# First-layer expert products with W1 in three float32r products, in a two-layer attention and mixture-of-experts kernel

## The chip, the cores and the metric

The kernel runs on one core of a Trainium2 chip. The metric is device microseconds of one execution, as the median of several runs.

## The reference, cut to what matters

`x` is 8 batches of 512 tokens of width 256. Two layers follow each other; each adds an attention part and a mixture-of-experts part to `x`. The change lies in the first layer, whose two parts are

```python
def _L0_attn_ref(xn, ...):               # 16 heads of 16, per batch
    attn = softmax(q @ k.T * Dh ** -0.5)
    std_out = attn @ v
    ...                                  # a gated "flow" term is added
    return (0.6 * std_out + 0.4 * flow) @ Wo

def _L0_ffn_ref(xn, Wr, W1, W2):         # 8 experts, each token goes to its best one
    xe = xn[dispatch]                    # 512 rows of width 256 for each expert
    h = maximum(xe @ W1[e], 0.0)         # W1[e] is 256 x 1024
    ye = h @ W2[e]                       # W2[e] is 1024 x 256
    ...                                  # scaled by the router's probability and put back
```

## The kernel before, in words

`phase_attention0_experts0` computes the first layer's attention and experts together, at 140 to 955 us of the span. Each engine has its own program; they meet only at semaphores. The work is cut into 8 passes `b` (one per batch) of 16 units `u` each. A unit holds one step of the attention of batch `b` (4 heads, 128 keys), and in addition the shares that `shares(b, u)` lists: products of the next batch, and of expert `b + 1`. The last pass has no next batch. Ahead of the first pass stands a run of shares for batch 0 and expert 0 (`b = -1`), in three groups: projections and the transposes `x`, then the `h` shares, then the `y` shares.

The shares that matter here: `q`, `k` (projections, split into a high and a low part, stored by DMA and loaded back stacked), `x` (transposes of the gathered expert rows `xe`, two of them, copied to `xeT`), `h` (eight products with W1, one for each 128 columns of F, L957), `y` (four products with W2, L964), `v`, `g`, `f`, `O`, `w` (the attention's value, gate, flow and output steps). All of them write to one of two PSUM banks in turn (`WB`); a share on TensorE waits until the bank's reader, two shares before, has freed it (`freed`). ScalarE reads `x` (L844), `h` (L847), `v`, `g` and `y`; both ScalarE and VectorE read `q` and `k` (high part L834, low part L1032).

TensorE's order within unit `u` is written out by hand: the first pair of score products for the next unit, the first maximum step, the shares of the unit, the second pair of score products, the second maximum step, and the value products (L922).

```python
for g, s in steps[0:1]:
    maxima(g, s)
for kind, n in todo:
    share(kind, b, n)
if t < LAST:
    scores(t + 1, 1)
for g, s in steps[1:2]:
    maxima(g, s)
values(t)
```

A maximum step writes two score products into the two banks of `MX` (L909), and VectorE reduces them (L1025). `MX` exists once, so every step on TensorE waits for the reduction of the step before (`max_taken`). VectorE's order within a unit is: reduction of the first step, the shares, `open_gates` (units 4 to 7), reduction of the second step. ScalarE's order is: two exponentials, a copy of `AV` in every fourth unit, the shares, two exponentials (L825).

GpSimd's queue loads the experts (`load_expert`): four gathers into `xe` once the `x` shares of the expert before are done, W1 as one 1 MB load once the last `h` share has read the old one, W2 once the last `y` share has. At the end 32 gathers bring the experts' rows back into the space of `W1`, `W2` and `hT` (`back`). The value products take the stationary operand `V` with 32 columns for each head, of which 16 are values, one is 1.0 and the others are filled by a memset (L787).

Of the kernel before, what the change touches and what calls it, by code (L numbers as in the profile page):

```python
# [9 lines left out]
ALU = mybir.AluOpType  # L10
# [582 lines left out]
def phase_attention0_experts0(nc, T, G):  # L593
# [50 lines left out]
    with ExitStack() as ctx:  # L644
# [3 lines left out]
        def sem(name):  # L648
            return G["signals"].take(nc, "a0_" + name)

        Wq, Wk, Wv, Wo, Wg, nbg = (G[n] for n in ("Wq", "Wk", "Wv", "Wo", "Wg", "nbg"))
        W1 = sb("W1", [P, C, F])
        W2 = sb("W2", [P, FT, D])
        xe = sb("xe", [P, J, D])
        xeT = sb("xeT", [P, C, N])
        hT = sb("hT", [P, FT, N])
        ysb = sb("ysb", [P, J, D])
        xnTb = sb("xnTb", [P, C, N])
# [2 lines left out]
        parts = sb("parts", [P, 2, 2, C, N], F32R)  # L661
        Qs = sb("Qs", [HALF + R + 2, RING, 2, N], F32R)
        Ks = sb("Ks", [P, RING, 2, N], F32R)
        V = sb("V", [P, 2, J, H, 32])
        nm = sb("nm", [P, 2, 2, 2 * J])
        nmp = sb("nmp", [QH * J, 2, P], F32R)
        gx = sb("gx", [P, C, N])
# [3 lines left out]
        rec = sb("rec", [P, 2, J * QH])  # L671
        stats = sb("stats2", [P, 8, 6])
        O = sb("O", [P, J, D])
        comb = sb("comb", [P, C, N])

        flat = [W1[:, :, :].rearrange("p c n -> p (c n)"), W2[:, :, :].rearrange("p c n -> p (c n)"),
                hT[:, :, :].rearrange("p c n -> p (c n)")]
        back = [f[:, k:k + D] for f in flat for k in range(0, f.shape[1], D)]
        assert len(back) >= NT
# [12 lines left out]
        y_out, x_added, v2_step = sem("y_out"), sem("x_added"), sem("v2_step")  # L692
        gathered = [sem(f"gathered0_{g}") for g in range(4)]
        x_var_ready, x_rstd_ready = sem("x_var_ready"), sem("x_rstd_ready")
        NSTACK = 16 * 4 * len(PRODUCTS)

        def bank(w):
# [13 lines left out]
        with nc.Block() as block:  # L711
# [72 lines left out]

            @block.gpsimd
            def _(pool):
                nc.gpsimd.memset(V[:, :, :, :, DH:32], 1.0).then_inc(vones_ready, 1)  # L787

                def load_expert(e):
                    if e:  # L790
                        wait_filled(pool, place["x", e - 2, 1])
                    for j in range(J):
                        nc.gpsimd.indirect_dma_start(
                            out=xe[:, j, :], out_offset=None, in_=T["xe"],
                            in_offset=bass.IndirectOffsetOnAxis(ap=G["rows_of"][:, e * J + j:e * J + j + 1], axis=0),
                            bounds_check=B * N - 1, oob_is_err=False).then_inc(xe_in, 16)
                    if e:
                        wait_filled(pool, place["h", e - 2, FT - 1])
                    nc.gpsimd.dma_start(W1[:, :, :], T["W1"][e].rearrange("(c p) n -> p c n", p=P)).then_inc(W1_in, 16)
                    if e:  # L800
                        wait_filled(pool, place["y", e - 2, J - 1])
                    nc.gpsimd.dma_start(W2[:, :, :], T["W2"][e].rearrange("(c p) n -> p c n", p=P)).then_inc(W2_in, 16)

                for e in range(B):
                    load_expert(e)
                pool.wait_ge(y_out, 16 * B)
                for t in range(NT):
                    nc.gpsimd.indirect_dma_start(
                        out=back[t], out_offset=None, in_=T["ye"],
                        in_offset=bass.IndirectOffsetOnAxis(ap=take0[:, t:t + 1], axis=0),  # L810
                        bounds_check=B * N - 1, oob_is_err=False).then_inc(gathered[t * 4 // NT], 16)
                pool.wait_ge(x_var_ready, 1)
                ts = slice(0, NT - J)
                nc.gpsimd.tensor_tensor(G["x_rstd"][:, ts], G["x_var"][:, ts], G["mhalf"][:, ts], ALU.pow).then_inc(x_rstd_ready, 1)

            @block.scalar
            def _(act):
# [9 lines left out]
                def share(kind, b, n):  # L827
                    w = place[kind, b, n]
                    if kind in ("q", "k"):
                        way = 0 if kind == "q" else 1  # L830
                        wait_filled(act, w)
                        if b >= 0:
                            act.wait_ge(parts_out, 64 * (b + 1))
                        A(parts[:, way, 0, n, :], bank(w), ACT.Copy, scale=(DH ** -0.5, 1.0)[way]).then_inc(high_ready, 1)  # L834
                    elif kind == "v":
                        wait_filled(act, w)
                        A(V[:, (b + 1) % 2, 2 * n:2 * n + 2, :, 0:DH], bank(w).rearrange("p (j h d) -> p j h d", j=2, d=DH),
                          ACT.Copy).then_inc(freed[w % 2], 1)
                    elif kind == "g":
                        wait_filled(act, w)  # L840
                        A(gx[:, n, :], bank(w), ACT.Exp, scale=-1.0, bias=nbg[:, n:n + 1]).then_inc(freed[w % 2], 1)
                    elif kind == "x":
                        wait_filled(act, w)
                        A(xeT[:, n, :], bank(w), ACT.Copy).then_inc(freed[w % 2], 1)  # L844
                    elif kind == "h":
                        wait_filled(act, w)
                        A(hT[:, n, :], bank(w), ACT.Relu).then_inc(freed[w % 2], 1)  # L847
                    elif kind == "y":
                        wait_filled(act, w)
                        if n == 0 and b >= 0:  # L850
                            act.wait_ge(y_out, 16 * (b + 1))
                        A(ysb[:, n, :], bank(w)[:, 0:D], ACT.Copy).then_inc(freed[w % 2], 1)
                        if n == J - 1:
                            wait_freed(act, place["y", b, J - 2])
                            wait_freed(act, w)
                            act.dma_start(T["ye"][(b + 1) * N:(b + 2) * N, :].rearrange("(j p) d -> p j d", p=P), ysb[:, :, :]).then_inc(y_out, 16)

                def copy_values(g):
                    act.wait_ge(av_done, 4 * g + 4)
# [6 lines left out]
                for u in range(3):  # L866
                    for kind, n in shares(-1, u):
                        share(kind, -1, n)
                exps(0, 0)
                exps(0, 1)  # L870
                for t in range(LAST + 1):
# [5 lines left out]
                        copy_values(t // 4 - 1)  # L877
                    for kind, n in todo:
                        share(kind, b, n)
                    if t < LAST:  # L880
                        exps(t + 1, 1)
                copy_values(B * NG - 1)
# [3 lines left out]
            def _(pe):  # L886
# [25 lines left out]
                def values(t):  # L912
# [2 lines left out]
                    pe.wait_ge(e_done, 4 * t + 4)  # L915
                    if c == 0 and g:
                        pe.wait_ge(ot_copied, g)
                    if c == 0 and hg == 0:
                        wait_freed(pe, place["v", b - 1, 0])
                        wait_freed(pe, place["v", b - 1, 1])  # L920
                    for q in range(QH):
                        mm = M(AV[32 * q:32 * q + 32, :], V[:, b % 2, c, hg * QH + q, :], PT[:, t % 2, q, :],  # L922
                               start=(c == 0), stop=(c == J - 1))
                    mm.then_inc(av_done, 1)

                def share(kind, b, n):
# [19 lines left out]
                    elif kind == "x":  # L946
                        if n == 0:
                            pe.wait_ge(xe_in, 16 * J * (b + 2))
                        for j in range(J):
                            mm = nc.tensor.transpose(out[:, j * P:(j + 1) * P], xe[:, j, n * P:(n + 1) * P], ident[:, :])  # L950
                    elif kind == "h":
                        if n == 0:
                            pe.wait_ge(W1_in, 16 * (b + 2))
                            wait_freed(pe, place["x", b, 0])
                            wait_freed(pe, place["x", b, 1])
                        for c in range(C):
                            mm = M(out, W1[:, c, n * P:(n + 1) * P], xeT[:, c, :], start=(c == 0), stop=(c == C - 1))  # L957
                    elif kind == "y":
                        if n == 0:
                            pe.wait_ge(W2_in, 16 * (b + 2))  # L960
# [58 lines left out]
            def _(ve):  # L1019
# [7 lines left out]
                def share(kind, b, n):  # L1027
                    w = place[kind, b, n]
                    if kind == "q" or kind == "k":
                        way = 0 if kind == "q" else 1  # L1030
                        ve.wait_ge(high_ready, 4 * (b + 1) + 2 * way + n + 1)
                        v.scalar_tensor_tensor(out=parts[:, way, 1, n, :], in0=bank(w), scalar=(DH ** -0.5, 1.0)[way],  # L1032
                                               in1=parts[:, way, 0, n, :].bitcast(F32), op0=ALU.mult, op1=ALU.subtract).then_inc(freed[w % 2], 1)
                    elif kind == "f":
                        wait_filled(ve, w)
                        ve.wait_ge(gates_open, 4 * (2 * (b + 1) + n + 1))
# [22 lines left out]
                    elif kind == "O":  # L1059
                        wait_filled(ve, w)  # L1060
                        wait_freed(ve, place["f", b - 2, n])
                        v.scalar_tensor_tensor(out=comb[:, n, :], in0=bank(w), scalar=0.6, in1=fl[:, (b - 1) % 2, n, :],
                                               op0=ALU.mult, op1=ALU.add).then_inc(freed[w % 2], 1)
                    elif kind == "w":
# [28 lines left out]
                def variances(ts):  # L1093
                    v.tensor_scalar(G["x_var"][:, ts], G["x_moments"][:, ts, 1], 1e-5, None, ALU.add).then_inc(x_var_ready, 1)

                v.memset(Ks[:, :, :, :].bitcast(F32), 1.0).then_inc(ones_ready, 1)
                for kind, n in shares(-1, 0):
                    if kind == "f":
                        open_gates(-1, 2 * n)
                        open_gates(-1, 2 * n + 1)  # L1100
                    share(kind, -1, n)
                for n in range(2 * J):
                    take_maxima(0, n)
                for n, (kind, m) in enumerate(shares(-1, 2)):
# [3 lines left out]
                for t in range(LAST + 1):  # L1108
# [5 lines left out]
                        share(kind, b, n)  # L1114
                    if b + 1 < B:
                        open_gates(b, u - 4)
                    for g, s in steps[1:2]:
                        take_maxima(g, s)
                    if b == B - 1 and u in (7, 9, 11):
# [1168 lines left out]
```

## Time and profile before

| | |
|---|---|
| median of 3 runs (lowest to highest) | 2196.06 us (2192.38 to 2201.72) |
| time of the profiled execution | 2191.35 us |
| its span, first to last instruction | 2189.6 us |
| TensorE busy in the span | 1985.2 us (91%) |
| VectorE, ScalarE, GpSimd busy | 1300.2 us (59%), 775.5 us (35%), 408.0 us (19%) |
| mean granted clock of TensorE | 0.941 of full speed |
| products with W1 (L957) | 256 records, 123.6 us busy |
| value products (L922) | 1024 records, 143.1 us busy |
| reductions of the maxima (L1025) | 256, 312.8 us busy |

A float32 product of 512 columns appears as two matmul records, a float32r product as one. Records of TensorE overlap, as a product is issued before the one ahead has ended; what a product costs in a stream is therefore read from start to start, not from its duration. In a row of the timeline the first number is the start, the second the time to the end of the group of instructions merged in it; a bracket gives the idle time of that engine just before, and what ended it. A row without a bracket started with no idle time worth listing before it.

### The profile page before, as it was taken

To read this page: it belongs to the slowest core of one execution; us is meant where nothing else is said; L and a number is where in the kernel's file an instruction comes from. 1 tells how busy PE (TensorE), PEld (TensorE's weight loads), DVE (VectorE), ACT (ScalarE), POOL (GpSimd) and SP (SyncE) were. 2 spreads that over 40 slices of the span, in tenths; PEclk is the share of its full clock that TensorE was granted. 3 is DMA by queue.
4 is the path that set the end of the run, shared out by engine and by line. 5 is a ranking of instruction groups with operands and counts; after the bars stand their busy time and mean duration, and the time that the engine had idled before them with its cause. 6 is when DMAs were issued, how large, how long until landed. Compare 5 with 4: busy or idle time off the path is not lost. (4 is left out here: it accounts for less than half of the span.)

```text
span 2189.6 us, 27852 instructions
## 1 busy us (share of the span) xinstructions
PE 1985.2 (91%) x8864; PEld 1110.2 (51%) x8864; DVE 1300.2 (59%) x3992; ACT 775.5 (35%) x1403; POOL 408.0 (19%) x381
## 2 busy tenths in 40 slices
PE   5978999999999999875599999996899999999997
PEld 5734344444444444345355566663346556555556
DVE  5544655656465655663788887772455655555453
ACT  4112544445444444521233333332122332332322
POOL 2120000000001000621422221111222312321321
PEclk9788999999999999955699999997999999999998
DMA  8362332323334231337211111112001001011010
GB/s 256 105 190 74 99 107 63 110 82 98 91 93 127 74 97 30 100 111 276 68 44 44 44 44 49 44 45 93 15 6 44 20 25 44 20 32 32 20 39 29
DMA packets 108525, 163.40 MB, mean 75 GB/s; under 512 B 21240, under 2 KB 69464, under 8 KB 108264
## 3 DMA queue, kind: packets, MB, share of 16 engines
q1 hardware_dynamic: 90264, 114.63, 16.6%
q0 software_dynamic: 13904, 42.87, 6.5%
q10 hardware_dynamic: 4224, 4.19, 0.7%
q8 instruction: 75, 1.23, 0.2%
q14 instruction: 58, 0.48, 0.1%
HBM read 108.14 MB, written 52.97 MB: 74 GB/s over the span
## 5 line engine op out<-in xcount | busy, mean ns | idle before, releaser
L1025 DVE TENSOR_REDUCE nm<-MX 128x2 f32<-128x1024 f32 x256 | 312.8, 1222 | 278.0 <-PE MX L909 277.0
L825 ACT ACTIVATE PT<-EX 128x512 f32<-128x512 f32 x512 | 277.6, 596 | 101.1 <-PE EX L897 98.7
L1641 PE MATMUL gp<-gate,xT 128*128 x568 | 258.1, 597 | 0.6 <-ACT xT L1591 0.6
L2121 DVE TENSOR_TENSOR pm<-S,wd 128x512 f32<-128x512 f32 (+3 forms) x256 | 113.7, 486 | 156.5 <-PE S L1988 156.2
L1641 PEld LDWEIGHTS gp<-gate,xT 128*128 128x128 f32 x568 | 103.3, 192 | 104.4 <-issue 104.4
L922 PE MATMUL AV<-PT,V 128*32 128x512 f32 x1024 | 143.1, 633 | 0.3 <-ACT OT L860 0.3
L897 PEld LDWEIGHTS EX<-Qs,Ks 50*128 50x128 f32 x512 | 49.2, 189 | 185.2 <-issue 89.6
L897 PE MATMUL EX<-Qs,Ks 50*128 50x512 f32 x512 | 132.2, 513 | 10.0 <-DMA Qs<-nmp 5.4
L1649 PE MATMUL yp<-lin,hidT 128*128 x568 | 134.4, 380 | 0.8 <-ACT hidT L1608 0.8
L909 PE MATMUL MX<-Ks,Qs 48*128 48x512 f32 x512 | 117.2, 452 | 18.0 <-DVE nm L1025 17.6
L1577 POOL DMA_INDIRECT xt<-scratch_xs,token_of x71 | 71.2, 1003 | 315.8 <-PE txp L1626 312.2
L957 PE MATMUL WB<-xeT,W 128*128 128x512 f32 x256 | 123.6, 614 | 5.1 <-DVEq L1048 4.3
L1682 DVE SCALAR_TENSOR_TENSOR z<-z,nrm,dz 16x2 f32<-16x2 f32 x511 | 116.4, 228 | 18.1
L2031 PE MATMUL WB<-xT,Wqkv 128*128 128x512 f32 x256 | 123.5, 609 | 1.7 <-ACT xT L1921 1.0
L964 PE MATMUL WB<-W,hT 128*128 128x256 f32 x512 | 117.6, 383 | 0.3 <-ACT hT L847 0.3
L1988 PE MATMUL S<-x_all 64*128 64x256 f32 (+3 forms) x512 | 104.2, 483 | 7.0 <-DVE pm L2121 7.0
L1649 PEld LDWEIGHTS yp<-lin,hidT 128*128 128x128 f32 x568 | 102.5, 190 | 12.5 <-issue 1.5
L1926 ACT ACTIVATE x_all<-WB,bqk 128x512 f32<-128x512 f32 x64 | 43.8, 687 | 181.1 <-PE WB L2031 181.1
L964 PEld LDWEIGHTS WB<-W,hT 128*128 128x128 f32 x512 | 94.7, 190 | 16.3 <-issue 4.8
L1938 ACT ACTIVATE hid<-WB,bf 128x512 f32<-128x512 f32 x64 | 44.1, 689 | 156.9 <-PE WB L2049 156.2
L2148 DVE TENSOR_TENSOR hTl<-hid,hTh 128x512 fp32r<-128x512 f32 x64 | 52.7, 824 | 78.2 <-ACT hTh L1940 77.2
L1861 POOL DMA_INDIRECT gt<-scratch_ys,slot x64 | 71.4, 1115 | 117.1 <-DVE y_all L2155 63.0
(376 smaller groups left out, 3330.3 us busy)
## 6 DMA issues: line engine op xcount, KB each, us to landing
W<-in_W POOLq DMA_DIRECT2D x16, 1024.0 KB, 6.6
scratch_parts<-parts SPq DMA_DIRECT2D x32, 512.0 KB, 3.7
Qs<-scratch_parts SPq DMA_DIRECT2D x192, 64.0 KB, 2.2
Ks<-scratch_parts SPq DMA_DIRECT2D x192, 64.0 KB, 2.2
scratch_ys<-ysb SPq DMA_DIRECT2D x71, 128.0 KB, 1.7
gate<-in_gate SPq DMA_DIRECT2D x16, 512.0 KB, 11.7
x_all<-in_x SPq DMA_DIRECT2D x8, 512.0 KB, 6.4
Wt<-in_Wt SPq DMA_DIRECT2D x8, 512.0 KB, 5.8
```

Of the source, the lines that this page charges most:

```text
L825: A(PT[:, t % 2, 2 * p + e, :], EX[:, (4 * t + 2 * p + e) % 3, :], ACT.Exp).then_inc(e_done, 1)
L897: mm = M(EX[:, (4 * t + 2 * p + e) % 3, :], Ks[rows, g % RING, p, c * P:(c + 1) * P], Qs[rows, g % RING, p, :], start=True, stop=True)
L909: mm = M(MX[:, e, :], Qs[rows, g % RING, p, j * P:(j + 1) * P], Ks[rows, g % RING, p, :], start=True, stop=True)
L922: mm = M(AV[32 * q:32 * q + 32, :], V[:, b % 2, c, hg * QH + q, :], PT[:, t % 2, q, :], start=(c == 0), stop=(c == J - 1))
L957: mm = M(out, W1[:, c, n * P:(n + 1) * P], xeT[:, c, :], start=(c == 0), stop=(c == C - 1))
L964: mm = M(out[:, 0:D], hT[:, f, n * P:(n + 1) * P], W2[:, f, :], start=(f == 0), stop=(f == FT - 1))
L1025: v.tensor_reduce(nm[:, g % 2, :, s], MX[:, :, :], AX.X, ALU.max, negate=True).then_inc(max_taken, 1)
L1641: mm = M(gp[:, g, :], xT[:, c, :], gate[:, c, ds(e, 1), g * HID:(g + 1) * HID].squeeze(1), start=(c == 0), stop=(c == C - 1))
L1649: mm = M(yp[:, 0:D], hidT[:, f, :], lin[:, ds(e, 1), f, :].squeeze(1), start=(f == 0), stop=(f == FT - 1))
L1682: link(V.scalar_tensor_tensor(out=z[:, :, t], in0=last, scalar=nrm[:, 1:2], in1=dz[:, :, t], op0=ALU.mult, op1=ALU.add))
L2031: mm = M(o, Wqkv[:, c, n * P:(n + 1) * P], xT2[:, c, :], start=(c == 0), stop=(c == C - 1))
L2121: V.tensor_tensor(pm[:, t % 2, e, 0:n], S[:, (2 * t + e) % 3, 0:n], weights(b, c), ALU.mult).then_inc(p_ready, 1)
```

## The change

W1 and the transposed expert rows are each split into a high and a low part in float32r, and `h` is formed as high times high, low times high and high times low: six float32r products for a share where there were two float32 ones. Raw W1 is held in a buffer of half the size and loaded in two halves of 512 KB. Four roundings of W1 on ScalarE (`round_w1`, 128x512 elements each) and four subtractions on VectorE (`low_w1`) for an expert stand in units 0, 1, 4 and 5, behind the unit's shares; ahead of the first pass all four stand between the first and the second group of shares. The `x` shares are rounded by ScalarE and subtracted by VectorE, which now frees the bank. `V` has 17 columns for each head in place of 32, and `AV` is cleared once. `comb` moves into the space of `ysb`, with two waits that go with it. The core of the diff:

```diff
-        W1 = sb("W1", [P, C, F])
+        W1h, W1l = sb("W1h", [P, C, F], F32R), sb("W1l", [P, C, F], F32R)
+        W1 = sb("W1", [P, C, F // 2])
-        xeT = sb("xeT", [P, C, N])
+        xeTh, xeTl = sb("xeTh", [P, C, N], F32R), sb("xeTl", [P, C, N], F32R)
-        V = sb("V", [P, 2, J, H, 32])
+        V = sb("V", [P, 2, J, H, DH + 1])
-        comb = sb("comb", [P, C, N])
+        comb = ysb[:, :, :].rearrange("p j d -> p (j d)").rearrange("p (c n) -> p c n", n=N)
+        W1_PARTS = 4
+        part_of_unit = {0: 0, 1: 1, 4: 2, 5: 3}
...
             def _(pool):
-                nc.gpsimd.memset(V[:, :, :, :, DH:32], 1.0).then_inc(vones_ready, 1)
+                nc.gpsimd.memset(V[:, :, :, :, DH:DH + 1], 1.0).then_inc(vones_ready, 1)
...
                     if e:
-                        wait_filled(pool, place["h", e - 2, FT - 1])
-                    nc.gpsimd.dma_start(W1[:, :, :], T["W1"][e].rearrange("(c p) n -> p c n", p=P)).then_inc(W1_in, 16)
+                        pool.wait_ge(w1_low, W1_PARTS * e)
+                    nc.gpsimd.dma_start(W1[:, :, :], T["W1"][e, :, 0:F // 2].rearrange("(c p) n -> p c n", p=P)).then_inc(W1_in, 16)
...
                     load_expert(e)
+                    pool.wait_ge(w1_low, W1_PARTS * e + W1_PARTS // 2)
+                    nc.gpsimd.dma_start(W1[:, :, :], T["W1"][e, :, F // 2:F].rearrange("(c p) n -> p c n", p=P)).then_inc(W1_in, 16)
...
             def _(act):
...
-                        A(xeT[:, n, :], bank(w), ACT.Copy).then_inc(freed[w % 2], 1)
+                        A(xeTh[:, n, :], bank(w), ACT.Copy).then_inc(xe_high, 1)
...
+                def round_w1(b, i):
+                    act.wait_ge(W1_in, 16 * (2 * (b + 1) + i // 2 + 1))
+                    if b >= 0:
+                        wait_filled(act, place["h", b - 1, FT - 1])
+                    A(W1h[:, :, w1_part(i)], W1[:, :, w1_part(i % 2)], ACT.Copy).then_inc(w1_high, 1)
...
                     for kind, n in todo:
                         share(kind, b, n)
+                    if u in part_of_unit and b + 1 < B:
+                        round_w1(b, part_of_unit[u])
                     if t < LAST:
                         exps(t + 1, 1)
...
             def _(pe):
...
-                        mm = M(AV[32 * q:32 * q + 32, :], V[:, b % 2, c, hg * QH + q, :], PT[:, t % 2, q, :],
+                        mm = M(AV[32 * q:32 * q + DH + 1, :], V[:, b % 2, c, hg * QH + q, :], PT[:, t % 2, q, :],
...
                     elif kind == "h":
+                        pe.wait_ge(w1_low, W1_PARTS * (b + 1) + n * W1_PARTS // FT + 1)
                         if n == 0:
-                            pe.wait_ge(W1_in, 16 * (b + 2))
...
-                        for c in range(C):
-                            mm = M(out, W1[:, c, n * P:(n + 1) * P], xeT[:, c, :], start=(c == 0), stop=(c == C - 1))
+                        for i, (w1, x) in enumerate(((W1h, xeTh), (W1l, xeTh), (W1h, xeTl))):
+                            for c in range(C):
+                                mm = M(out, w1[:, c, n * P:(n + 1) * P], x[:, c, :], start=(i + c == 0), stop=(i + c == C + 1))
...
             def _(ve):
...
+                    elif kind == "x":
+                        ve.wait_ge(xe_high, C * (b + 1) + n + 1)
+                        v.tensor_tensor(xeTl[:, n, :], bank(w), xeTh[:, n, :], ALU.subtract).then_inc(freed[w % 2], 1)
...
+                        ve.wait_ge(y_out, 16 * min(B, b + 1))
                         v.scalar_tensor_tensor(out=comb[:, n, :], in0=bank(w), scalar=0.6, in1=fl[:, (b - 1) % 2, n, :],
...
+                def low_w1(b, i):
+                    ve.wait_ge(w1_high, W1_PARTS * (b + 1) + i + 1)
+                    v.tensor_tensor(W1l[:, :, w1_part(i)], W1[:, :, w1_part(i % 2)], W1h[:, :, w1_part(i)], ALU.subtract).then_inc(w1_low, 1)
...
                     if b + 1 < B:
                         open_gates(b, u - 4)
+                        if u in part_of_unit:
+                            low_w1(b, part_of_unit[u])
                     for g, s in steps[1:2]:
                         take_maxima(g, s)
```

## Rows read from the trace of the kernel before

**Rows 1.** Windows: us, then busy time of PE, PEld, DVE, ACT, POOL; granted clock, DMA

```profile
500.00:600.00 100.00, 96.59 (x458) 45.71 (x456) 58.81 (x77) 48.70 (x92) 5.79 (x6) 1.00 0.31 93
912.00:916.00 4.00, 3.15 (x20) 0.95 (x18) 3.06 (x5) 3.04 (x6) 3.03 (x3) 1.00 0.36 100
```

**Rows 2.** Timeline, unit 8 of one pass: two `h` shares, then the score products

```profile
541.72 3.70 PE L957 MATMUL WB<-xeT,W 128*128 128x512 f32 x8
...
545.35 0.50 PE L897 MATMUL EX<-Qs,Ks 50*128 50x512 f32 x2
```

**Rows 3.** Timeline, second layer: six float32r products of a share, then the next line

```profile
1642.31 0.74 PE L2049 MATMUL WB<-xT3h,Wf1h 128*128 128x512 f32 x2
...
1643.82 0.28 PE L2013 MATMUL Y<-Wf2h,hTh 128*128 128x256 f32 x1
```

**Rows 4.** Timeline, end of unit 0: low part of `q`, second reduction, next maximum step

```profile
496.25 0.69 DVE L1032 SCALAR_TENSOR_TENSOR parts<-WB,parts 128x512 fp32r<-128x512 f32 x1 [1.03 <-ACT parts L834]
...
496.86 1.22 DVE L1025 TENSOR_REDUCE nm<-MX 128x2 f32<-128x1024 f32 x1
...
498.23 0.50 PE L909 MATMUL MX<-Ks,Qs 48*128 48x512 f32 x2 [0.55 <-DVE nm L1025]
```

**Rows 5.** Timeline, end of unit 1: copy of `x`, second reduction, next maximum step

```profile
501.29 0.60 ACT L844 ACTIVATE xeT<-WB 128x512 f32<-128x512 f32 x1
...
501.96 1.23 DVE L1025 TENSOR_REDUCE nm<-MX 128x2 f32<-128x1024 f32 x1
...
503.24 0.50 PE L909 MATMUL MX<-Ks,Qs 48*128 48x512 f32 x2
```

**Rows 6.** Timeline, end of unit 2: second reduction, next maximum step

```profile
507.31 1.22 DVE L1025 TENSOR_REDUCE nm<-MX 128x2 f32<-128x1024 f32 x1
...
508.59 0.51 PE L909 MATMUL MX<-Ks,Qs 48*128 48x512 f32 x2
```

**Rows 7.** Timeline, end of unit 4: copy of `h`, next maximum step

```profile
519.15 0.60 ACT L847 ACTIVATE hT<-WB 128x512 f32<-128x512 f32 x1 [1.03 <-PE WB L957]
...
521.19 0.51 PE L909 MATMUL MX<-Ks,Qs 48*128 48x512 f32 x2
```

**Rows 8.** Timeline, end of unit 5: copy of `v`, next maximum step

```profile
526.43 0.60 ACT L837 ACTIVATE V<-WB 128x512 f32<-128x512 f32 x1 [4.11 <-PE WB L939]
...
528.41 0.50 PE L909 MATMUL MX<-Ks,Qs 48*128 48x512 f32 x2
```

**Rows 9.** Timeline, end of unit 7: the next maximum step

```profile
541.29 0.50 PE L909 MATMUL MX<-Ks,Qs 48*128 48x512 f32 x2 [0.33 <-DVE nm L1025]
```

**Rows 10.** Lines L2148 and L1940 of the second layer: ns shortest/median/longest, first and last start

```profile
L2148 DVE TENSOR_TENSOR hTl<-hid,hTh x64: 683/692/2390, 1640.9 to 2183.1; 128x512 fp32r<-128x512 f32 x64
L1940 ACT ACTIVATE hTh<-hid x64: 629/632/633, 1640.2 to 2182.5; 128x512 fp32r<-128x512 f32 x64
```

**Rows 11.** Timeline ahead of the first pass: copy of the last `x`, `h` shares 0 and 2

```profile
148.07 0.60 ACT L844 ACTIVATE xeT<-WB 128x512 f32<-128x512 f32 x1 [3.61 <-PE WB L950]
...
148.81 3.75 PE L957 MATMUL WB<-xeT,W 128*128 128x512 f32 x4 [0.78 <-ACT xeT L844]
...
155.57 1.98 PE L957 MATMUL WB<-xeT,W 128*128 128x512 f32 x4
```

**Rows 12.** DMA issues: size, median us from issue to landing

```profile
W<-in_W POOLq DMA_DIRECT2D x16, 1024.0 KB, 6.6
...
xnTb<-scratch_xnT SPq DMA_DIRECT2D x8, 512.0 KB, 3.9
```

**Rows 13.** Weight loads in 490 to 590 us: xcount, busy us, mean ns

```profile
L922 PEld LDWEIGHTS AV<-PT,V 128*32 128x32 f32 x136 | 2.7, 108 | 6.2 <-issue 6.2
...
L968 PEld LDWEIGHTS WB<-ident,nm 128*16 128x16 f32 x4 | 0.4, 88 | 0.8 <-issue 0.7
```

**Rows 14.** Timeline, second layer: a GpSimd addition, and the low part L2148 beside it

```profile
1664.42 2.35 POOL L1877 TENSOR_TENSOR y_all<-y_all,bout 128x1024 f32<-128x1024 f32 x1 [3.64 <-DVE xh L2096]
...
1664.93 2.39 DVE L2148 TENSOR_TENSOR hTl<-hid,hTh 128x512 fp32r<-128x512 f32 x1 [0.59 <-ACT hTh L1940]
```

More of the change, by code:

```diff
@@ L673, in phase_attention0_experts0 @@
         O = sb("O", [P, J, D])
-        comb = sb("comb", [P, C, N])
-        flat = [W1[:, :, :].rearrange("p c n -> p (c n)"), W2[:, :, :].rearrange("p c n -> p (c n)"),
+        comb = ysb[:, :, :].rearrange("p j d -> p (j d)").rearrange("p (c n) -> p c n", n=N)
+        flat = [W1[:, :, :].rearrange("p c n -> p (c n)"), xe[:, :, :].rearrange("p j d -> p (j d)"), W2[:, :, :].rearrange("p c n -> p (c n)"),
                 hT[:, :, :].rearrange("p c n -> p (c n)")]
@@ L694, in phase_attention0_experts0, with w1_part @@
         x_var_ready, x_rstd_ready = sem("x_var_ready"), sem("x_rstd_ready")
+        av_clear = sem("av_clear")
+        w1_high, w1_low, xe_high = sem("w1_high"), sem("w1_low"), sem("xe_high")
+        W1_PARTS = 4
+        part_of_unit = {0: 0, 1: 1, 4: 2, 5: 3}
+        def w1_part(i):
+            return slice(i * F // W1_PARTS, (i + 1) * F // W1_PARTS)
         NSTACK = 16 * 4 * len(PRODUCTS)
@@ L851, in share @@
                             act.wait_ge(y_out, 16 * (b + 1))
+                        if n == 0 and b > 0:
+                            wait_filled(act, place["w", b, 1])
                         A(ysb[:, n, :], bank(w)[:, 0:D], ACT.Copy).then_inc(freed[w % 2], 1)
@@ L868, in _ @@
                         share(kind, -1, n)
+                    if u == 0:
+                        for i in range(W1_PARTS):
+                            round_w1(-1, i)
                 exps(0, 0)
@@ L917, in values @@
                         pe.wait_ge(ot_copied, g)
+                    if t == 0:
+                        pe.wait_ge(av_clear, 1)
                     if c == 0 and hg == 0:
@@ L1094, in variances @@
                     v.tensor_scalar(G["x_var"][:, ts], G["x_moments"][:, ts, 1], 1e-5, None, ALU.add).then_inc(x_var_ready, 1)
+                def low_w1(b, i):
+                    ve.wait_ge(w1_high, W1_PARTS * (b + 1) + i + 1)
+                    v.tensor_tensor(W1l[:, :, w1_part(i)], W1[:, :, w1_part(i % 2)], W1h[:, :, w1_part(i)], ALU.subtract).then_inc(w1_low, 1)
+                v.memset(AV[:, :], 0.0).then_inc(av_clear, 1)
                 v.memset(Ks[:, :, :, :].bitcast(F32), 1.0).then_inc(ones_ready, 1)
@@ L1101, in _ @@
                     share(kind, -1, n)
+                for i in range(W1_PARTS):
+                    low_w1(-1, i)
                 for n in range(2 * J):
```

## The prediction
> **What bounds the kernel now.** I read three views: the windows, for who is busy in the stretch that is changed; the timeline of one of the eight passes, for what ends each wait there; and the groups by line, for prices. In the passes TensorE is busy 96.6% of the time at the full granted clock, 2.4 GHz, while VectorE has 59% and ScalarE 49% [rows 1]. By shares alone, work moved from TensorE to the other two should be a plain gain. The timeline says otherwise. The maximum step exists once: TensorE may not write it again before VectorE has reduced it. Between the second maximum step of a unit and the first of the next unit TensorE has only the value products and one pair of scores to do, hardly more than the reduction's 1.23 us. The rows show the slack used up: in unit 1 the reduction ends at 503.19 and the step starts at 503.24 [rows 5]; at the end of unit 2 it is 508.53 and 508.59 [rows 6]; at the end of units 0 and 7 TensorE already waits 0.55 and 0.33 us for VectorE [rows 4, 9]. Whatever the change puts on VectorE after a unit's shares and before the second reduction is therefore seen by TensorE in full, however idle VectorE is elsewhere. That is exactly where the new subtractions stand.
>
> **What TensorE saves.** Two `h` shares take from 541.72 to 545.35, 3.63 us, so one takes 1.815 [rows 2]. The second layer has the new form already: six float32r products of 512 columns from 1642.31 to 1643.82, 1.51 us [rows 3]. A share saves 0.305 us; I use 0.31. In a pass with a next batch there are eight. Units 8, 9, 10 and 11 hold six of them, and there VectorE has nothing new: 6 x 0.31 = 1.86 us. The one in unit 7 saves nothing: TensorE waits for VectorE at the end of that unit already [rows 9], and a shorter share lengthens that wait. The one in unit 4 is counted below.
>
> The Trainium skill, "FP8 and Floating Point Precision", section "TensorE Precision Notes", counts four passes through the array for a true float32 product. Three products in place of four passes would make a share 1.815 x 3/4 = 1.36 us, an estimate, and six shares of seven passes 6 us cheaper than by the row. The row of the same form decides: a sixth less, not a quarter.
>
> **What VectorE and ScalarE add.** Prices: a subtraction of 128x512 from SBUF takes 0.69 us (median), the rounding on ScalarE 0.63 [rows 10]. Back to back on VectorE an operation costs less, as its end overlaps the next: the low part of `q` starts at 496.25, the reduction behind it at 496.86, so 0.61 [rows 4].
>
> - Unit 0: the rounding runs on ScalarE behind the second `q`, beside VectorE's low part of it; the subtraction goes in between that and the reduction, which has no gap before it [rows 4]. +0.63.
> - Unit 1: the reduction at 501.96 follows VectorE's work without a gap. The copy of `x` ends at 501.89 [rows 5]; the low part of `x` takes VectorE from 501.94, the rounding ends at 502.5, and the low part of W1 follows. Two operations go in: +1.22.
> - Unit 2: the low part of the second `x` goes in ahead of a reduction that has no gap [rows 6]. +0.62.
> - Unit 4: here VectorE waits for ScalarE. The share is 0.31 shorter, so the copy of `h` runs from 518.84 to 519.44 [rows 7]; the rounding ends at 520.05, the subtraction lets the reduction start at 520.68, which ends at 521.91; the next step starts at 521.96 where it was 521.19 [rows 7]. +0.77, the saving of the share taken off.
> - Unit 5: the copy of `v` ends at 527.03 [rows 8], the rounding at 527.63, the reduction starts at 528.27 and ends at 529.50; the next step goes from 528.41 [rows 8] to 529.55. +1.14.
>
> The sum is 4.38 us for a pass, less 1.86: +2.52, and for the seven passes with a next batch +17.6 us. In units 0, 1, 4 and 5 the second pair of exponentials also starts some 0.6 us later behind the rounding. What waits for it is the first pair of scores of the next unit, issued just ahead of the maximum step; it is late by 0.2 to 0.3 us, within the wait of the maximum step, so it adds nothing.
>
> **Ahead of the first pass.** The four roundings stand on ScalarE before the first copy of `h`, and the second half of W1 is asked for only after two subtractions. The last copy of `x` ends at 148.67 [rows 11]; VectorE then does the low part of `x` and two subtractions, to 150.6. The load lands 5 us later, my middle between a 512 KB load and the 1 MB one of W1 (3.9 and 6.6 [rows 12]). Two more roundings and subtractions end at 157.6, and the reduction at 158.8. Only then do the second maximum step and `h` share 2 run, at 159.3 where share 2 began at 155.57 [rows 11]. That is 3.7 later, less 6 x 0.31 for the shares that follow: +1.8. The wait of 4 us may drop the clock once more. Share 0 stands behind such a wait and took 3.75 us where share 2 took 1.98 [rows 11], so that would cost 1.8. I take +3; the ends, by the landing and the clock, are 0 and 6.
>
> **Values in 17 columns.** The products stream the same 512 columns. What is shortened is their weight load: 108 ns with 32 columns, 88 ns with 16 [rows 13], so 0.02 us. If every one of 1,024 loads were exposed this gave 20 us; if all were hidden, nothing. Their busy time lies nearly wholly beside products, so I take one exposed load a unit and half the units held by VectorE: -1 us. Clearing `AV`, the smaller memset and the waits of `comb` on the stores of `ysb` (issued at a unit 15, needed in the next unit 3) cost nothing. GpSimd's halves of W1 are asked for at the end of units 1 and 5, at the earliest some 16 us before they are rounded (unit 1's end to unit 4's copy of `h` [rows 5, 7]), so the passes cover loads of 4 to 7 us [rows 12]; a landing of over 16 us would uncover them.
>
> **The sum.** 17.6 + 3 - 1 = +19.6 us on the profiled execution's own 2191.35 us: 2211. Its time lies 4.7 us under the median of the runs shown, 2196.06, which would put the same step at 2216. I forecast 2212. Half a per cent, 11 us, is about what a measurement of this kernel can tell from no change.
>
> **The rivals.**
> - *The insertions hide.* If VectorE had slack of 0.7 us or more in front of the next step, only TensorE's side would count: 7 shares x 0.31 x 7 passes = -15.2, +3, -1: 2178. For it speaks the 59%; against it the rows without a gap. The place that decides is the end of unit 1: faster if its next maximum step still follows within 0.2 us of TensorE being free.
> - *Half hides.* If ScalarE's rounding or VectorE's subtraction overlap more than the back-to-back price says, so that half of the 4.38 stays: +0.33 x 7 + 3 - 1 = +4: 2196, no change that can be told.
> - *Port.* A subtraction beside a GpSimd addition took 2.39 in place of 0.69 [rows 14]. If the 28 subtractions of the passes met this, they would add 1.70 x 28 = 47.6: 2259. The Trainium skill, "SBUF — State Buffer", section "Who interferes with whom", has a VectorE instruction with two SBUF inputs contend with a GpSimd one that reads SBUF; the row agrees. But GpSimd is busy 5.8% of a pass [rows 1], with gathers that start behind the second `x`, in unit 2, and no subtraction of W1 stands there.
> - *No cheaper products.* If a float32r product of these tiles cost a float32 record, 1.815 / 4 = 0.454, a share took 2.72: 64 x 0.91 = 58 us, in place of the 15 us saved in the sum: about 2284. The rows of the second layer speak against it [rows 3].
>
> **How the numbers follow.** Forecast 0.71, with its own range 2200 to 2226 by the ends of the start, the weight loads and a tenth of a us on each insertion; insertions hide 0.10; half hides 0.13; port 0.04; no cheaper products 0.02. The clock is no case of its own: in the last pass, with TensorE busy 3.15 of 4 us between waits for VectorE, the granted clock stayed full [rows 1]. Slower by over 0.5%: 0.69 of the forecast's 0.71, and 0.06 of the last two, 0.75. Within 0.5%: half hides and the forecast's low end, 0.15. Faster: 0.10. The range, 2191 to 2232, leaves out the first and the last two cases.
>
> **What would show it.** Right: idle time of TensorE before the maximum step, ended by the reduction, of about 0.5 to 1.3 us at the end of units 0, 1, 2, 4 and 5, some 4.5 us a pass and 30 us in all; each of the seven passes about 2.5 us longer; six products in 1.5 us; ScalarE waiting for the second half of W1 once, ahead of the first pass. Wrong: a shorter pass, no such idle time, or GpSimd's loads named as what ended waits of ScalarE in the passes.

## The result and the profile after

The changed kernel takes 2218.99 us (median; 2217.03 to 2223.09) where the kernel before, on the same chip, takes 2195.61 (2192.38 to 2201.72): 1.0116 times as long, 95% interval 1.0091 to 1.0141. The change costs 23 us. The profiled execution of the changed kernel took 2223.09 us, 31.7 more than the one of before (2191.35). The profiled execution of before is faster than all of its four timed runs, and that of the changed kernel is its slowest, so the two profiles lie further apart than the medians.

From the pages of the two kernels: the maximum step of before in the first fence; the span, the maximum step and the value products of the changed kernel in the second. After the bar stand busy us, mean ns of one, and the idle time ahead of them with what ended it.

```profile
L909 PE MATMUL MX<-Ks,Qs 48*128 48x512 f32 x512 | 117.2, 452 | 18.0 <-DVE nm L1025 17.6
```

```profile
span 2221.4 us, 28286 instructions
L932 PE MATMUL MX<-Ks,Qs 48*128 48x512 f32 x512 | 118.0, 456 | 52.9 <-DVE nm L1051 52.8
L947 PE MATMUL AV<-PT,V 128*17 128x512 f32 x1024 | 141.4, 626 | 0.3 <-ACT OT L878 0.3
```

The first thing to read is one idle time: ahead of the maximum step TensorE waits 52.8 us for the reduction, where the same row of before has 17.6. The waits of the passes alone say it more sharply (us in total, times, longest), before in the first fence and after in the second.

```profile
PE MX L909 <- DVE nm L1025: 14.6, 22, 3.2
```

```profile
PE MX L932 <- DVE nm L1051: 44.9, 51, 3.1
```

That is 30.3 us more. One wait of 0.55 us of the kernel before lies just ahead of its first line's window, so the true difference is 29.8 us, in 28 more waits. Where they lie is seen in the timeline of one pass, units 0 to 3: the new subtractions (L1062, L1128), the reductions, the maximum steps, and the gates' share of unit 3.

```profile
516.52 0.68 DVE L1128 TENSOR_TENSOR W1l<-W,W1h 128x512 fp32r<-128x512 f32 x1
517.12 1.22 DVE L1051 TENSOR_REDUCE nm<-MX 128x2 f32<-128x1024 f32 x1
518.48 0.49 PE L932 MATMUL MX<-Ks,Qs 48*128 48x512 f32 x2 [1.04 <-DVE nm L1051]
519.01 1.23 DVE L1051 TENSOR_REDUCE nm<-MX 128x2 f32<-128x1024 f32 x1 [0.68 <-PE MX L932]
...
522.18 0.69 DVE L1062 TENSOR_TENSOR xeTl<-WB,xeTh 128x512 fp32r<-128x512 f32 x1
522.78 0.68 DVE L1128 TENSOR_TENSOR W1l<-W,W1h 128x512 fp32r<-128x512 f32 x1
523.38 1.22 DVE L1051 TENSOR_REDUCE nm<-MX 128x2 f32<-128x1024 f32 x1
524.66 0.50 PE L932 MATMUL MX<-Ks,Qs 48*128 48x512 f32 x2 [0.96 <-DVE nm L1051]
525.20 1.23 DVE L1051 TENSOR_REDUCE nm<-MX 128x2 f32<-128x1024 f32 x1 [0.59 <-PE MX L932]
...
528.74 0.68 DVE L1062 TENSOR_TENSOR xeTl<-WB,xeTh 128x512 fp32r<-128x512 f32 x1
529.34 1.22 DVE L1051 TENSOR_REDUCE nm<-MX 128x2 f32<-128x1024 f32 x1
530.61 0.51 PE L932 MATMUL MX<-Ks,Qs 48*128 48x512 f32 x2 [0.63 <-DVE nm L1051]
531.16 1.23 DVE L1051 TENSOR_REDUCE nm<-MX 128x2 f32<-128x1024 f32 x1 [0.60 <-PE MX L932]
...
533.03 3.58 PE L968 MATMUL WB<-xnTb,Wg 128*128 128x512 f32 x4 [0.89 <-DVE ysb L1092]
536.54 0.58 PE L920 MATMUL EX<-Qs,Ks 50*128 50x512 f32 x2
...
539.22 1.23 DVE L1051 TENSOR_REDUCE nm<-MX 128x2 f32<-128x1024 f32 x1 [0.60 <-PE MX L932]
```

Each subtraction stands straight ahead of a reduction, with no gap, and the maximum step behind it has waited 1.04, 0.96 and 0.63 us, where before it waited 0.55 and then not at all [rows 4, 5, 6]. The other half of the story is in the last lines: the four products of L968 take from 533.03 to 536.54, and the same four take 1.98 us in the kernel before (at 511.01 there). The windows say why (columns as in rows 1; the granted clock is the third number from the end):

```profile
500.00:600.00 100.00, 92.15 (x454) 46.50 (x452) 60.12 (x80) 48.50 (x92) 6.51 (x7) 0.98 0.31 92
528.00:532.00 4.00, 3.37 (x24) 1.49 (x24) 3.26 (x4) 2.65 (x6) 2.71 (x3) 1.00 0.97 344
532.00:536.00 4.00, 3.11 (x6) 0.97 (x4) 1.58 (x3) 0.00 (x0) 1.40 (x2) 0.66 0.79 273
534.00:535.00 1.00, 1.00 (x3) 0.48 (x2) 0.00 (x0) 0.00 (x0) 0.00 (x0) 0.50 0.64 180
```

The clock fell to 1.2 GHz, half, behind the three waits. TensorE's share of these 100 us is 92.15% where it was 96.59 [rows 1].

Units 4 and 5 (the rounding on ScalarE, then the subtraction), unit 7, and unit 8, which holds two `h` shares:

```profile
543.00 0.62 ACT L874 ACTIVATE W1h<-W 128x512 fp32r<-128x512 f32 x1
543.66 0.69 DVE L1128 TENSOR_TENSOR W1l<-W,W1h 128x512 fp32r<-128x512 f32 x1 [1.02 <-ACT W1h L874]
545.63 0.50 PE L932 MATMUL MX<-Ks,Qs 48*128 48x512 f32 x2 [0.97 <-DVE nm L1051]
...
553.90 0.50 PE L932 MATMUL MX<-Ks,Qs 48*128 48x512 f32 x2 [0.88 <-DVE nm L1051]
...
566.78 0.49 PE L932 MATMUL MX<-Ks,Qs 48*128 48x512 f32 x2 [0.65 <-DVE nm L1051]
567.21 0.74 PE L983 MATMUL WB<-xeTh,W1h 128*128 128x512 f32 x2
...
570.19 0.50 PE L920 MATMUL EX<-Qs,Ks 50*128 50x512 f32 x2
```

Two shares take 2.98 us instead of 3.63 [rows 2], 1.49 each. In unit 7 the shorter share only lengthens the wait, 0.65 for 0.33 [rows 9].

The whole of a pass is counted in units: from the start of a unit's first reduction to that of the next (in the timeline above, unit 1 is 525.20 - 519.01 = 6.19). Passes are counted from 0. Passes 1 to 6 agree to some hundredths, but for unit 3.

| unit | before, us | after, us | difference | forecast |
|---|---|---|---|---|
| 0 | 6.76 | 7.36 | +0.60 | +0.63 |
| 1 | 5.02 | 6.19 | +1.17 | +1.22 |
| 2 | 5.36 | 5.95 | +0.59 | +0.62 |
| 3 | 6.39 | 6.39, or 7.96 to 8.07 | 0, or +1.65 | 0 |
| 4 | 6.21 | 6.96 | +0.75 | +0.77 |
| 5 | 7.22 | 8.28 | +1.06 | +1.14 |
| 8 and 11 | 6.20, 6.12 | 5.54, 5.46 | -0.66 each | -0.62 each |
| 9 and 10 | 6.35, 4.80 | 6.03, 4.47 | -0.33 each | -0.31 each |
| 6, 7, 12 to 15 | 37.9 | 37.9 | 0 | 0 |
| pass | 98.37 | 100.58, or 102.2 | +2.2, or +3.8 | +2.52 |

The long unit 3 is that of passes 1 to 4; in passes 5 and 6 it keeps its 6.39 though the three waits are the same (1.05, 0.96 and 0.62).

The ledger of the two profiled executions, +31.7: the passes with a next batch +21.9, of which five drops of the clock are 8.0 (four in unit 3, 6.6; one in unit 9 of the first pass, 1.45) and the waits less the savings 13.9; ahead of the first pass +9.8, of which 3.7 are there when the first `q` product starts (124.79 for 121.06; over the ten profiles of this case it is 119.8 to 125.4), behind phases that nobody touched, so 6.1 for the stretch itself; the last pass and the second layer 0. How the 23 us of the medians divide is not shown.

Ahead of the first pass: GpSimd's request for the second half of W1, ScalarE's rounding of it, the reduction behind it, and the maximum step.

```profile
155.02 0.71 POOL L815 DMA_DIRECT2D W<-in_W  x1 [27.47 <-DVE W1l L1128]
...
161.74 1.15 ACT L874 ACTIVATE W1h<-W 128x512 fp32r<-128x512 f32 x2 [7.91 <-DMA W<-in_W]
...
163.61 1.22 DVE L1051 TENSOR_REDUCE nm<-MX 128x2 f32<-128x1024 f32 x1
...
164.89 0.79 PE L932 MATMUL MX<-Ks,Qs 48*128 48x512 f32 x2 [5.46 <-DVE nm L1051]
```

The half is there 6.7 us after it is asked for, and TensorE stands 5.46 us. Behind that wait the granted clock falls to half for part of the time, where the kernel before has 1.00 from 156 to 168 us:

```profile
164.00:168.00 4.00, 3.11 (x8) 2.11 (x8) 2.06 (x2) 0.00 (x0) 0.74 (x1) 0.58 1.08 196
168.00:172.00 4.00, 4.00 (x12) 2.29 (x10) 1.23 (x1) 0.68 (x2) 0.00 (x0) 0.57 0.62 148
```

This fall is part of the 6.1 us and not one of the five above.

### The profile page after: what moved, and what is told of

It reads as the page before. It is cut to its first block and busy times, and to the rows that moved or that the text cites. A ratio compares the mean times of both kernels' runs of the same rounds, so it can differ in the third digit from the quotient of the medians.

```text
span 2221.4 us, 28286 instructions
## 1 busy us (share of the span) xinstructions
PE 1980.0 (89%) x8992; PEld 1138.4 (51%) x8992; DVE 1329.8 (60%) x4041; ACT 792.1 (36%) x1435; POOL 411.0 (19%) x389
## 5 line engine op out<-in xcount | busy, mean ns | idle before, releaser
L932 PE MATMUL MX<-Ks,Qs 48*128 48x512 f32 x512 | 118.0, 456 | 52.9 <-DVE nm L1051 52.8
L947 PE MATMUL AV<-PT,V 128*17 128x512 f32 x1024 | 141.4, 626 | 0.3 <-ACT OT L878 0.3
L2187 DVE TENSOR_TENSOR hTl<-hid,hTh 128x512 fp32r<-128x512 f32 x64 | 52.8, 824 | 77.9 <-ACT hTh L1979 76.9
L932 PEld LDWEIGHTS MX<-Ks,Qs 48*128 48x128 f32 x512 | 49.8, 188 | 91.9 <-DVE nm L1051 66.2
```

The lines of the kernel that those rows point to most:

```text
L932: mm = M(MX[:, e, :], Qs[rows, g % RING, p, j * P:(j + 1) * P], Ks[rows, g % RING, p, :], start=True, stop=True)
L947: mm = M(AV[32 * q:32 * q + DH + 1, :], V[:, b % 2, c, hg * QH + q, :], PT[:, t % 2, q, :], start=(c == 0), stop=(c == J - 1))
```

## The experiments

The question was which of three things makes the 23 us: the place of the new operations in VectorE's order (the theory), ScalarE's rounding ahead of the exponentials, or the float32r products and the clock themselves. Every edit is against the changed kernel but for the last.

**Double one cost.** In the passes a second, unused subtraction is made into a buffer of its own.

```diff
+                    if b >= 0:
+                        v.tensor_tensor(W1x[:, 0, :, :], W1[:, :, w1_part(i % 2)], W1h[:, :, w1_part(i)], ALU.subtract)
                     v.tensor_tensor(W1l[:, :, w1_part(i)], ...)
```

> In each of the seven passes the subtraction that forms the low part of W1 is done twice in units 0, 1, 4 and 5 (the second result goes nowhere). Theory A, VectorE's work ahead of the second reduction is seen by TensorE in full: units 0, 1, 4 and 5 each longer by 0.61 us than in the changed kernel (7.36, 6.19, 6.96, 8.28 go to 7.97, 6.80, 7.57, 8.89), a pass by 2.4, the run by about 17 us (2236). Theory B, the added time comes from ScalarE's roundings, the loads or the clock and VectorE's work hides: units within 0.2 us, run by under 4 us. The granted clock: if the waits of TensorE lower it in unit 3, more passes than five of seven, or all, show it.

Measured: 2246.07 us, ratio 1.0255 (1.0233 to 1.0278). Units 0, 1, 4 and 5 are 7.97, 6.79, 7.57 and 8.88: each 0.60 to 0.61 longer than in the changed kernel. TensorE shows the same 0.6 us as a longer wait, at the end of units 0 and 1 of pass 3, where the changed kernel has 1.04 and 0.96 (the second is a tenth longer than the 1.55 of other passes, as the clock fell in this unit):

```profile
522.01 0.49 PE L934 MATMUL MX<-Ks,Qs 48*128 48x512 f32 x2 [1.65 <-DVE nm L1053]
...
530.42 0.51 PE L934 MATMUL MX<-Ks,Qs 48*128 48x512 f32 x2 [1.66 <-DVE nm L1053]
```

An operation in this place costs TensorE its whole back-to-back price. On top of it the clock falls in every pass, in some twice, but in other units (unit 5 of pass 1 takes 10.75) and in no unit 3, so passes 1 to 6 are 104.5 to 106.2 us. Of what was expected of the clock, the fall in every pass came and its place did not.

**Move only the subtraction of W1.**

```diff
                     if b + 1 < B:
                         open_gates(b, u - 4)
-                        if u in part_of_unit:
-                            low_w1(b, part_of_unit[u])
                     for g, s in steps[1:2]:
                         take_maxima(g, s)
+                    if u in part_of_unit and b + 1 < B:
+                        low_w1(b, part_of_unit[u])
```

> Only the four subtractions of W1 in a pass move behind the second reduction of their unit; the roundings on ScalarE and the low parts of x stay. Theory A: unit 0 from 7.36 back to 6.8, unit 1 from 6.19 to 5.6, unit 4 from 6.96 to 6.0 or, if the late exponentials show, 6.2, unit 5 from 8.28 to 7.2 to 7.5; a pass from 100.6 to about 97.9, the run about 19 us shorter and 6 to 8 more if the clock no longer drops: 2193 to 2200. Theory B (ScalarE's rounding ahead of the exponentials is what costs): units within 0.2 us of the changed kernel, run within 4 us of 2219.

Measured: 2194.30 us, ratio 1.0000 (0.9983 to 1.0018): the same instructions in another order, and the 23 us are gone. Units 0 and 5 are back at 6.76 and 7.22, so the rounding, which still stands ahead of ScalarE's second exponentials there, costs nothing. Unit 2, where the low part of `x` still precedes the reduction, keeps its 5.94. Unit 4 is 5.88, 0.33 under the kernel before: the share's saving shows once nothing stands in front of it. A pass takes 97.15 us, or 98.8 where unit 3 falls to half clock (passes 3 to 6), though the waits at the end of units 0 to 2 are only 0.45, 0.35 and 0.63 us here.

**Move only the subtraction of `x`.**

```diff
-                        share(kind, b, n)
+                        if kind != "x":
+                            share(kind, b, n)
...
                     for g, s in steps[1:2]:
                         take_maxima(g, s)
+                    for kind, n in todo:
+                        if kind == "x":
+                            share(kind, b, n)
```

> In the changed kernel only the low parts of x move behind the second reduction; the subtractions of W1 stay ahead of it. Theory A: unit 1 from 6.19 to 5.6, unit 2 from 5.95 to 5.4 to 5.6, units 0, 4 and 5 unchanged (7.36, 6.96, 8.28); a pass without a clock drop 99.5. The clock: if waits in units 1 and 2 lower it in unit 3, drops there become rarer than five of seven; they may stay, as units 0, 4 and 5 still wait.

Measured, one time: 2213.06 us. Unit 2 is 5.35 (0.60 less), but unit 1 is 6.10, a miss: VectorE now waits there for ScalarE's rounding, which comes behind the copy of `x`, and the subtraction of W1 starts hardly earlier.

```profile
514.21 0.69 DVE L1128 TENSOR_TENSOR W1l<-W,W1h 128x512 fp32r<-128x512 f32 x1 [0.43 <-ACT W1h L874]
514.82 1.22 DVE L1051 TENSOR_REDUCE nm<-MX 128x2 f32<-128x1024 f32 x1
```

Unit 3 no longer falls to half clock, but unit 9 does, in passes 1, 3 and 5 (7.4 to 7.5 for 6.03), and unit 6 in pass 0.

**Move all of it:** both subtractions behind the second reduction, and the rounding behind the second exponentials.

```diff
-                    if u in part_of_unit and b + 1 < B:
-                        round_w1(b, part_of_unit[u])
                     if t < LAST:
                         exps(t + 1, 1)
+                    if u in part_of_unit and b + 1 < B:
+                        round_w1(b, part_of_unit[u])
```

> The subtractions of W1 and the low parts of x move behind the second reduction of their unit, the roundings behind the second exponentials. Theory A: units 0, 1, 2 back to 6.77, 5.01 and 5.36, unit 4 to 5.9 (a share 0.31 shorter), unit 5 to 7.2; a pass about 96.1 in place of 100.6 and 98.4 before; the run about 2181 to 2187, faster than the kernel before by 9 to 14 us. Theory B: no better than 2210. The clock: if TensorE's waits cause the drop in unit 3, that unit is 6.39 in all passes; if the float32r products cause it, some passes keep 8.0.

Measured: 2180.87 us, ratio 0.9947 (0.9928 to 0.9966). Every one of passes 1 to 6 takes 96.23 to 96.27 us, 2.1 less than before, and none of them has a drop of the clock (pass 0 has one, in unit 6). The same float32r products run, so the products alone do not make the drops of the changed kernel. Timeline and window of that kernel:

```profile
496.45 1.21 DVE L1051 TENSOR_REDUCE nm<-MX 128x2 f32<-128x1024 f32 x1
497.59 0.68 DVE L1128 TENSOR_TENSOR W1l<-W,W1h 128x512 fp32r<-128x512 f32 x1
...
501.55 1.23 DVE L1051 TENSOR_REDUCE nm<-MX 128x2 f32<-128x1024 f32 x1
502.69 0.68 DVE L1062 TENSOR_TENSOR xeTl<-WB,xeTh 128x512 fp32r<-128x512 f32 x1
503.29 0.68 DVE L1128 TENSOR_TENSOR W1l<-W,W1h 128x512 fp32r<-128x512 f32 x1
503.88 1.22 DVE L1051 TENSOR_REDUCE nm<-MX 128x2 f32<-128x1024 f32 x1
```

```profile
500.00:600.00 100.00, 96.11 (x490) 49.23 (x490) 64.57 (x85) 53.39 (x101) 6.51 (x7) 1.00 0.29 93
```

Behind its second reduction VectorE had waited some 0.6 us for TensorE's next step anyway (0.59 to 0.68 in the timeline of the changed kernel). One subtraction fits there (unit 0 is 6.76); two don't wholly, and delay the reduction of the next unit (unit 1 is 5.53, with unit 2's 5.09 a quarter of a us over what was expected of the two).

**Round the second half later, ahead of the first pass,** behind the third `h` copy and the third reduction.

```diff
-                    if u == 0:
-                        for i in range(W1_PARTS):
-                            round_w1(-1, i)
+                        if (kind, n) in (("x", C - 1), ("h", 2)):
+                            for i in (0, 1) if kind == "x" else (2, 3):
+                                round_w1(-1, i)
```

> Only the run of shares ahead of the first pass is changed: roundings and subtractions 3 and 4 of expert 0 follow the third copy of h and the third reduction, so that two products with W1 more run beside the load of the second half. Theory A: TensorE's wait of 5.5 us for the first reduction goes, the first pass begins about 5 us sooner after the phase's start, the run is about 5 us shorter (2214). Rival, the first pass waits for the stacked q and k or the placed maxima anyway: under 1 us.

Measured: 2211.95 us, ratio 1.0076 (1.0054 to 1.0098), by the two ratios 0.4% under the changed kernel, though their intervals overlap a little. The trace is clearer. From the first `q` product to the first score product it takes 72.79 us, where the changed kernel takes 80.53 and the kernel before 74.41; ScalarE's wait for the half is gone, and the granted clock is full from 160 to 172 us. The five profiled kernels that keep the changed kernel's start take 77.4 to 80.7, so that start is 3.0 to 6.2 us longer than before's, and all of it goes with the wait for the half and the fall of the clock behind it, which all five show.

**Both together:** the edits of the last two experiments in one kernel.

> The two moves together: all new work of the passes behind the reductions and the second exponentials, and the start in two steps. Theory A: passes of 96.2 us as in the run with the move alone, the start some 6 us shorter (72 to 75 us from the first q product to the first score product): 2173 to 2177, against 2193 of the kernel before. If the parts don't add up, because the first pass waits for the placed maxima: 2179 to 2183.

Measured: 2177.30 us (2170.19 to 2181.71), ratio 0.9909 (0.9893 to 0.9926). The pass takes 96.26 us and the start 72.5. This version beats both kernels: the one before by 0.9%, the changed one by 2.0% (0.9909 / 1.0116 = 0.980).

**And the gates too:** `open_gates`, four more operations of VectorE in each of units 4 to 7, is also moved behind the second reduction.

```diff
                     for g, s in steps[1:2]:
                         take_maxima(g, s)
...
+                    if b + 1 < B:
+                        open_gates(b, u - 4)
```

> As the kernel with both moves, and the gates (2.3 us on VectorE in units 4 to 7, which stood ahead of the second reduction in the kernel before as well) behind it too. Theory A, what counts is only what stands ahead of the second reduction: unit 7 from 5.69 to about 5.1 and units 4 to 6 not longer, a pass 0.5 to 1.2 us shorter, the run 3 to 8 us shorter than with both moves. Rival, the work behind the reduction now delays the first reduction of the next unit past the second maximum step: units 5 or 6 longer by up to 1 us, no gain.

Measured: 2196.14 us, ratio 1.0001 (0.9987 to 1.0014), a miss. Units 7 and 8 are shorter (5.09 and 4.0 in most passes), but unit 4 takes 8.21 and unit 5 from 8.8 to 10.4, with drops of the clock in every pass. The timeline shows unit 4's end:

```profile
524.84 0.69 DVE L1128 TENSOR_TENSOR W1l<-W,W1h 128x512 fp32r<-128x512 f32 x1 [0.22 <-ACT W1h L874]
...
527.64 1.16 DVE L1051 TENSOR_REDUCE nm<-MX 128x2 f32<-128x1024 f32 x1
...
529.45 3.01 PE L964 MATMUL WB<-Wv,xnTb 128*128 128x256 f32 x8 [2.15 <-DVE x_all L1097]
```

2.8 us of work were put where 0.6 had been free: the next reduction and the share behind it are late, and TensorE waits 2.15 us for a bank.

**17 columns alone,** in the kernel before, with the one clearing of `AV`.

```diff
-        V = sb("V", [P, 2, J, H, 32])
+        V = sb("V", [P, 2, J, H, DH + 1])
```

> The kernel before with only the 17 columns of V and the clearing of AV. Theory A: the same 512 columns are streamed, a few hundredths of a us a unit at most: 0 to -3 us, units 12 to 15 within 0.03 us of 6.23, 6.16, 6.53, 6.14. Rival, the narrower weight loads count in every product: -10 to -20 us.

Measured: 2192.08 us, ratio 0.9991 (0.9979 to 1.0003), every unit of passes 1 to 6 as before to 0.02 us, with one exception: unit 9 of pass 1 has a drop of the clock (7.99 for 6.35), in a kernel with neither the new waits nor the float32r products. What the narrower values give is space, 2 x 4 x 16 x 15 x 4 = 7,680 bytes of each partition; the changed kernel with 32 columns was not tried.

## Why the prediction was right or wrong

- **The bound** held: one `MX`, the reduction on TensorE's path. The forecast 4.5 us of waits a pass, ended by the reduction at the end of units 0, 1, 2, 4 and 5, measured 1.04 + 0.95 + 0.64 + 0.97 + 0.88 = 4.48 (pass 1). Doubling and moving the subtraction show it from both sides.
- **The insertions** were sized at 4.38 us a pass and measured 4.17, each at its back-to-back price or some hundredths less. No subtraction of W1 in the passes took over 0.69 us, so the port was not met.
- **The savings** were 1.98 us a pass, forecast 1.86; 0.33 a share. The Trainium skill's count of passes ("FP8 and Floating Point Precision", "TensorE Precision Notes") had led to an estimate of 1.36 us for a share; the trace has 1.49, near the 1.51 of the second layer's row. Unit 7 gave nothing, as forecast.
- **The late exponentials** were forecast at nothing: shown for units 0 and 5 by moving the subtractions and leaving the roundings.
- **The step that failed** is "The clock is no case of its own". It was argued from one stretch with such waits at full clock. The three waits in a row of units 0 to 2, which the change itself lengthens or adds, are followed by half clock in unit 3 in four passes of seven, 1.65 us each, and another drop falls in the first pass: 8.0 us of the profiled execution, 40% of the forecast sum, put at nothing. Over the kernels here drops are more frequent where waits were added; what sets off the single drop is not shown.
- **The start** was mis-sized: the half of W1 took 6.7 us, not 5, and the clock did fall behind the wait, which the prediction had as a possible 1.8 us and counted in part. The stretch is 6.1 us longer in the profiled execution and 3.0 to 6.2 in the five kernels with this start, where 3 was taken and 0 to 6 allowed.
- **The 17 columns** gave none of the 1 us: with them alone a pass without a drop takes 98.36 to 98.40 us, before 98.36 to 98.38.

For a pass without a drop the forecast was +2.52 and the measurement +2.2; that excess hid part of what the clock and the start took. The first pass, without its drop, is only 0.8 us longer. Measured, the changed kernel lies 7 us over the forecast of 2212, in its own range, by a sum with one term missing; that it came so near is in part luck.

## What to carry to other kernels

In an engine's fixed order, ask of a new operation not how idle that engine is but who waits for the next instruction behind it: the same 28 subtractions, on the same engine, made the kernel 1.2% slower ahead of the reduction, and behind it the loss was gone. The free time behind an instruction is as long as the wait that the trace shows there (0.6 us here), and what doesn't fit delays the next round. Where a change adds several short waits in a row to TensorE, put in a term for its clock, as a case with a chance of its own.

## What was not expected of the hardware

No wait of TensorE in units 0 to 3 of the pass shown is longer than 1.04 us, and it is busy for 2.90 to 3.66 us of each 4 us from 516 to 532; still the granted clock fell to half behind them. With nearly the same waits it fell in passes 1 to 4 and not in 5 and 6. With longer waits in units 0 and 1 (1.65 and 1.55, the doubled subtraction) it never fell in unit 3 but elsewhere, and with shorter ones (0.45, 0.35 and 0.63, the subtraction of W1 moved) it still fell there in four passes. What decides in which pass and unit it falls stays open: no experiment separated it from the waits.

What the profiles show, one of each kernel, is how often. Of the seven passes with a next batch the kernel before has a drop in none, and one pass each has one with 17 columns alone, with all of it moved, and with the start changed as well. With the new waits left in, in part or in full, it is four (W1's subtraction moved; `x`'s moved; the start changed) or five (the changed kernel); with the subtraction doubled, or with the gates moved, which brings a wait of 2.15 us, it is all seven.
